# Order of TensorE's pieces, GpSimd's value writes and VectorE's placements in a macaron attention kernel

## The diff under test

TensorE: the value projection is issued tile by tile and the pieces get new places in the four steps of a block; the output projections of a block number 3, 4, 4, 5 instead of 2, 5, 4, 5; dots come ahead of the transpose of the outputs; the value projection waits only for the placement that read its bank, the dots for all of them. GpSimd: one 128-partition write of both row halves becomes two 64-partition writes of the key rows. VectorE: placing the dots no longer waits for GpSimd; the second half is placed in the fourth step instead of the second; the queries' minimum stays first after the first step's outputs. Counts of the semaphores follow.

```diff
@@ -778,9 +778,14 @@
                         pool.wait_ge(sk_ready, 4 * h + (bl + 1))
                         pool.wait_ge(v_raw, 4 * h + (bl + 1))
 
-                        nc.gpsimd.tensor_tensor(addend[r][:, t0:t0 + 4, :, :], vraw[:, :, :].unsqueeze(2).broadcast_to([P, 4, 2, DV]),
-                                                nb_head[r][:, :].unsqueeze(1).unsqueeze(1).broadcast_to([P, 4, 2, DV]),
-                                                ALU.mult).then_inc(c_v, 1)
+                        for half in range(2):
+                            rows = slice(half * SEG, (half + 1) * SEG)
+                            if half:
+                                pool.wait_ge(c_v, 8 * h + (2 * bl + 1))
+                            nc.gpsimd.tensor_tensor(addend[r][rows, t0:t0 + 4, half, :], vraw[rows, :, :],
+                                                    nb_head[r][rows, :].unsqueeze(1).broadcast_to([SEG, 4, DV]),
+                                                    ALU.mult).then_inc(c_v, 1)
+                        pool.wait_ge(c_v, 8 * h + (2 * bl + 2))
 
                     def place_keys(h, r, bl):
                         t0 = first_tile(bl)
...
@@ -872,18 +877,17 @@
                             pe.wait_ge(kt_ready, 4 * h + bl)
                             by_halves(bank[1][:, :], 1).then_inc(k_psum, 1)
 
-                        def v(half):
-                            if half == 0:
-                                pe.wait_ge(c_dot, 16 * h + 4 * bl)
-                            for t in range(2 * half, 2 * half + 2):
-                                tt = (first_tile(bl) + t) * P
-                                for k in range(KC):
-                                    mm = nc.tensor.matmul(bank[2][:, t * P:(t + 1) * P], xnT[:, k, tt:tt + P], wv[r][:, k, :],
-                                                          start=(k == 0), stop=(k == KC - 1))
-                            if half == 1:
+                        def v(t):
+                            if t == 0 and 4 * h + bl:
+                                pe.wait_ge(c_dot, 16 * h + 4 * bl - 2)
+                            tt = (first_tile(bl) + t) * P
+                            for k in range(KC):
+                                mm = nc.tensor.matmul(bank[2][:, t * P:(t + 1) * P], xnT[:, k, tt:tt + P], wv[r][:, k, :],
+                                                      start=(k == 0), stop=(k == KC - 1))
+                            if t == 3:
                                 mm.then_inc(v_psum, 1)
 
-                        return q, k_, lambda: v(0), lambda: v(1)
+                        return q, k_, [lambda t=t: v(t) for t in range(4)]
 
                     def local(h, r, bl):
 
@@ -917,6 +921,8 @@
                             pe.wait_ge(pt_ready, 4 * h + (bl + 1))
                             pe.wait_ge(v_rest, 4 * h + (bl + 1))
                             pe.wait_ge(v_raw, 4 * h + (bl + 1))
+                            if 4 * h + bl:
+                                pe.wait_ge(c_dot, 16 * h + 4 * bl)
                             for j in range(2):
                                 for m in range(2):
                                     for g in range(2):
@@ -974,31 +980,30 @@
                         if c == ROWG - 1:
                             mm.then_inc(wo_psum, 1)
 
-                    WO_AT = ((0, (3, 3)), (2, (1, 1, 2, 3, 3)), (7, (1, 1, 2, 3)), (11, (1, 1, 2, 3, 3)))
-
                     def head(h, r, first=False, last=False):
 
 
                         n = 1 - r
+                        wo_done = 0
                         for bl in range(NBLK):
-                            before, after = [[], [], [], []], [[], [], [], []]
+                            wo_parts = 0 if first else (3, 4, 4, 5)[bl]
+                            wo = [lambda c=wo_done + i: project_out(h - 1, n, c) for i in range(wo_parts)] + [lambda: None] * 5
+                            wo_done += wo_parts
+                            dots = []
                             if not (first and bl == 0) and not (last and bl):
-
-                                after[0].append(local(h + 1, n, bl - 1)[3] if bl else local(h, r, NBLK - 1)[3])
-                            if not last:
-                                q, k, v0, v1 = project(h + 1, n, bl)
+                                dots.append(local(h + 1, n, bl - 1)[3] if bl else local(h, r, NBLK - 1)[3])
+                            if last:
+                                before = [[], [], [wo[0]], [wo[1]]]
+                                after = [dots, [], [], [wo[2], wo[3], wo[4]]]
+                            else:
+                                q, k, v = project(h + 1, n, bl)
                                 keysT, scores, probsT, _ = local(h + 1, n, bl)
-                                before[0].append(q)
-                                before[1].append(k)
-                                before[2].append(scores)
-                                after[2].append(v0)
-                                before[3] += [v1, keysT]
-                                after[3].append(probsT)
-                            if not first:
-                                c0, parts = WO_AT[bl]
-                                for sub in parts:
-                                    after[sub].append(lambda c=c0: project_out(h - 1, n, c))
-                                    c0 += 1
+                                if bl:
+                                    before = [[q], [k], [wo[2], v[0], scores], [v[2], v[3], keysT]]
+                                    after = [dots, [wo[0], wo[1]], [v[1]], [wo[3], wo[4], probsT]]
+                                else:
+                                    before = [[q], [k], [v[2], scores], [wo[0], wo[1], keysT]]
+                                    after = [dots, [v[0], v[1]], [v[3]], [wo[2], probsT]]
                             for sub in range(4):
                                 s = 4 * bl + sub
                                 read(h, r, s)
...
@@ -1006,31 +1011,38 @@
                                     piece()
                                 if s < NSEG - 1:
                                     update(h, r, s)
+                                if sub == 0:
+                                    for piece in after[0]:
+                                        piece()
                                 if s and s % 2 == 0:
                                     transpose_out(h, s // 2 - 1)
                                 elif s == 0 and not first:
                                     transpose_out(h - 1, NSEG // 2 - 1)
-                                for piece in after[sub]:
-                                    piece()
+                                if sub:
+                                    for piece in after[sub]:
+                                        piece()
...
@@ -1212,6 +1224,8 @@
 
                         def row_sum():
                             dve.wait_ge(p_ready, 16 * h + (4 * bl + 4))
+                            if 4 * h + bl:
+                                dve.wait_ge(c_dot, 16 * h + 4 * bl)
                             nc.vector.reciprocal(rr[:, :], rs[:, :]).then_inc(p_rsum, 1)
 
                         return q_min_, k_min_, q_feature, k_feature, rest, row_max, row_sum
@@ -1221,7 +1235,6 @@
                         t0 = first_tile(bl)
                         n = 4 * h + (bl + 1)
                         dve.wait_ge(p_rsum, n)
-                        dve.wait_ge(c_v, n)
                         dve.wait_ge(dot_psum, n)
                         for g in halves:
                             other = slice((1 - g) * SEG, (2 - g) * SEG)
...
@@ -1262,14 +1275,16 @@
                                 q_min_, k_min_, q_feature, k_feature, rest, row_max, row_sum = prep(h + 1, 1 - r, bl, loads)
                             for sub in range(4):
                                 step(h, r, 4 * bl + sub)
+                                if sub == 0 and not last:
+                                    q_min_()
+                                if sub in (0, 3):
+                                    if bl == 0:
+                                        place_dots(h, r, 3, [sub // 3])
+                                    elif not last:
+                                        place_dots(h + 1, 1 - r, bl - 1, [sub // 3])
                                 if not last:
-                                    for piece in ([q_min_], [k_min_, q_feature], [row_max, k_feature], [rest, row_sum])[sub]:
+                                    for piece in ([], [k_min_, q_feature], [row_max, k_feature], [rest, row_sum])[sub]:
                                         piece()
-                                if sub < 2:
-                                    if bl == 0:
-                                        place_dots(h, r, 3, [sub])
-                                    elif not last:
-                                        place_dots(h + 1, 1 - r, bl - 1, [sub])
```

(19 more changed lines are left out.)

## The computation

```python
def step(carry, seg):
    mem, z = carry
    qq, kk, vv = seg
    sigma_q = jax.nn.elu(qq) + 1.0
    scores = jnp.einsum('bhsk,bhtk->bhst', qq, kk) / scale
    scores = jnp.where(causal_mask, scores, -jnp.inf)
    att_dot = jax.nn.softmax(scores, axis=-1) @ vv
    att_mem = sigma_q @ mem / (sigma_q @ z)
    sigma_k = jax.nn.elu(kk) + 1.0
    delta = vv - sigma_k @ mem / (sigma_k @ z)
    mem_new = mem + jnp.einsum('bhsk,bhsv->bhkv', sigma_k, delta)
    z_new = z + sigma_k.sum(axis=-2, keepdims=True).transpose(0, 1, 3, 2)
    att = beta * att_mem + (1.0 - beta) * att_dot
    out = att.reshape(Bsz, SEG, H * DV) @ Wo
    return ((mem_new, z_new), out)
# scan over 16 segments, for all heads; beta = sigmoid(betas)
```

## The kernel as it stood

| what | value |
|---|---|
| time, median of 3 runs | 1438.25 us (1434.38 to 1442.05) |
| profiled execution, its own time | 1447.28 us |
| its span in the profile | 1445.5 us |
| mean granted TensorE clock | 0.906 |
| PE busy | 1164.8 us, 81% |
| PEld busy | 927.9 us, 64% |
| DVE busy | 782.0 us, 54% |
| ACT busy | 569.6 us, 39% |
| POOL busy | 473.3 us, 33% |

### Profiler output for the unedited kernel

How to read it: one execution, slowest core, us unless ns; L and a number is a source line. 1 busy time by engine, 2 the same in 40 slices (tenths; PEclk the granted TensorE clock), 3 DMA queues, 4 the chain that set the end, 5 groups by cost and what they waited for, 6 DMA issues and landing times. The chain is left out here.

```text
span 1445.5 us, 25585 instructions
## 1 busy us (share of the span) xinstructions
PE 1164.8 (81%) x9364; PEld 927.9 (64%) x9364; DVE 782.0 (54%) x2284; ACT 569.6 (39%) x1560; POOL 473.3 (33%) x590
## 2 busy tenths in 40 slices
PE   5985553377999999999999999999999873996664
PEld 4553232356788888888888888888888652553332
DVE  6741111645766667766766766676676425841111
ACT  3111111434555555555555555555555322101111
POOL 0122222023444444444444444444434310012222
PEclk9997666678999999999999999999999996997766
DMA  9739993400000000000000000000000208629993
GB/s 269 186 106 279 227 225 71 145 0 16 14 4 20 20 2 20 20 1 19 20 2 20 20 1 20 20 1 19 20 1 5 63 5 235 186 91 243 273 257 74
DMA packets 98913, 116.25 MB, mean 80 GB/s; under 512 B 5600, under 2 KB 94704, under 8 KB 98544
## 3 DMA queue, kind: packets, MB, share of 16 engines
q1 hardware_dynamic: 89968, 93.76, 26.2%
q0 software_dynamic: 8832, 21.01, 5.4%
HBM read 98.99 MB, written 15.76 MB: 79 GB/s over the span
## 5 line engine op out<-in xcount | busy, mean ns | idle before, releaser
L1085 ACT COPY mem<-bank 128x258 f32<-128x258 f32 x240 | 90.1, 376 | 351.9 <-PE bank L952 332.0
L781 POOL TENSOR_TENSOR addend<-vraw,nb_head 128x1024 f32<-128x1024 f32 x64 | 152.4, 2382 | 181.8 <-ACT vraw L1071 181.8
L952 PE MATMUL bank<-outs,pad 128*128 128x129 f32 x960 | 153.8, 282 | 45.6 <-DVE outs L1247 45.6
L952 PEld LDWEIGHTS bank<-outs,pad 128*128 128x128 f32 x960 | 131.6, 191 | 70.6 <-issue 49.3
L942 PE MATMUL bank<-mem,sg_kq 128*128 128x129 f32 x1024 | 167.5, 286 | 10.9 <-ACT mem L1085 10.9
L806 POOL COPY outs<-outs 64x256 f32<-64x256 f32 x128 | 50.5, 394 | 373.4 <-DVE outs L1247 373.4
L942 PEld LDWEIGHTS bank<-mem,sg_kq 128*128 128x128 f32 x1024 | 145.4, 192 | 38.0 <-ACT mem L1085 19.9
L1247 DVE SCALAR_TENSOR_TENSOR outs<-bank,rden,addend 128x128 f32<-128x128 f32 x512 | 156.4, 347 | 9.3 <-DVE rden L1242 0.3
L881 PE MATMUL bank<-wv,xnT 128*128 128x128 f32 x1024 | 137.8, 279 | 6.0 <-DVE addend L1230 6.0
L798 POOL TENSOR_TENSOR pad<-neg_sk,own_half 128x256 f32<-128x256 f32 x240 | 142.1, 609 | 0.0
L1230 DVE TENSOR_TENSOR addend<-bank,rr 64x256 f32<-64x256 f32 x256 | 107.4, 419 | 62.7 <-PE bank L924 43.4
(11 more groups left out here) (156 smaller groups left out, 2110.7 us busy)
## 6 DMA issues: line engine op xcount, KB each, us to landing
wg<-in_w_gate SPq DMA_DIRECT2D x32, 704.0 KB, 10.9
wu<-in_w_up SPq DMA_DIRECT2D x32, 704.0 KB, 12.8
wd<-in_w_down SPq DMA_DIRECT2D x32, 384.0 KB, 12.7
wd<-in_w_down SPq DMA_DIRECT2D x32, 320.0 KB, 14.1
dispatch_table<-xw POOLq DMA_DIRECT2D x2, 2560.0 KB, 12.6
x_sb<-in_x SPq DMA_DIRECT2D x4, 512.0 KB, 7.2
tok_row<-slot_tokens POOLq DMA_DIRECT2D x2, 1024.0 KB, 6.5
ffn_sum<-x_sb POOLq DMA_DIRECT2D x4, 512.0 KB, 3.5
```

The source lines that it names most:

```text
L781: nc.gpsimd.tensor_tensor(addend[r][:, t0:t0 + 4, :, :], vraw[:, :, :].unsqueeze(2).broadcast_to([P, 4, 2, DV]), nb_head[r][:, :].unsqueez ...
L952: mm = nc.tensor.matmul(bank[4][:, b * BM:b * BM + MV], pad[s % PADS][:, b, :], outs[s % 4][:, b, :], start=(s == 0 and b == 0), stop=True ...
L1085: nc.scalar.copy(mem[:, :, :], bank[4][:, :].rearrange("p (b c) -> p b c", c=BM)[:, :, 0:MV]).then_inc(mem_ready, 1)
```

## A guess before measuring

The prediction took a nearly full TensorE and the memory recurrence (read, divide, update, copy back) as the limits of the head loop. 1438 - 24 (blocks) - 1 (last head, first projections) is 1413; it took 1414 us, range 1401 to 1431.

## On the chip

The edit saved 2.9% of the run time.

| | before | after |
|---|---|---|
| time, median | 1440.15 us (1434.38 to 1449.14, 4 runs) | 1401.49 us (1399.12 to 1404.87, 4 runs) |
| ratio, 95% interval | | 0.9709 (0.967 to 0.9748) |
| profiled execution, its span | 1445.5 us | 1397.3 us |
| mean granted clock | 0.906 | 0.912 |
| first expert FFN up to the first projection | 280.7 us | 268.8 us |

The two profiled spans differ by 48.2 us, the medians by 38.7; the quotient of the two medians, 0.9731, lies inside the interval of the ratio. The first FFN, which the change does not touch, took 11.9 us less in the second profile. It took 268.8 to 272.3 us in the profiles of the change and of all six experiments, so the 280.7 us belong to this one execution of the kernel before. The three attention rows give 5.1 + 32.2 + 1.1 = 38.4 us.

What follows compares the result with a forecast made beforehand.

Steps and rivals of the forecast that it cites:

- TensorE is nearly full, and the slack is the update's wait for the outputs in each block: Head loop: 94.42 of 100 us are matmuls; the update waits 28.8 us for the outputs, once in each of 52 blocks.
- The third step is long because only the scores stand between read and update: Third step of a block: 4.18 us against 3.3 for a quarter block; update idles 0.66 us, later pieces delay the next read.
- a danger: VectorE's longer third and fourth steps stall TensorE by 0.8 us a block, giving 1450 us; chance of slower 0.07.
- a third step of 4.18 us: Example block before the change: third read at 731.02 us, next at 735.20, where a quarter block would be 3.3 us.
- The price per block: Each block: fillers ahead of the third update remove nearly all of 28.8/52 = 0.55 us plus some pushes, about 0.6 us.
- About 0.6 us a block won, 0.2 us lost to the copy of the transposed probabilities, 24 us net in 60 blocks: Head blocks: 0.6 us less idle, 0.2 us new stall behind the read; net 0.4 us in 60 blocks, 24 us.
- The first projections and the last head give 1 us: Ahead of the first head and in the last head: may give 1 us together.
- The last head: Last head: part of the 1 us it may give together with the first projections.
- VectorE's wait for GpSimd is off TensorE's path, count 0: Placing dots: no longer waiting for GpSimd frees VectorE by 12.0 us, off TensorE's path, counted as 0.
- The later placement delays the values' product and stalls TensorE: VectorE's 0.86 us placement ahead of the values' product makes dots, keys' transpose and copies late: 0.8 us a block, 1450 us.
- GpSimd's two halves take about the same time: GpSimd's write: two halves are the same 1024 elements a partition in total, so about the same time, off the path.
- 24 + 1 us: Forecast saving: 24 us net from 60 blocks, 1 us from the last head and first projections; 1438 becomes 1413 us.

## Review

### Why the prediction was wrong in size, and where it was right

The main cause of the measured 38.7 us: in the third step of each block VectorE did a 0.86 us placement of dots before that step's division, while TensorE had only the scores to do before its update. The update so began 1.77 us after the read, with 0.54 us of idle time, in three of a head's four blocks, and 1.9 us after it in the other. The change removes this twice over, by moving the placement to the fourth step and by putting an output projection and a value tile ahead of the update. Undoing both, with the rest of the change kept, brought heads of 53.23 us back (53.24 before) and 1433.84 us, a ratio of 0.9937; undoing TensorE's order alone left the ratio at 0.9773, undoing the placement alone at 0.9736, against 0.9709 for the whole change. With the change left out but for one cure, the later placement saves 26 and TensorE's order 29 of the 32.2 us that the heads gained. The granted clock was 1.00 in the middle heads of every kernel, so it has no part in this.

Step by step:

- "TensorE is nearly full, and the slack is the update's wait for the outputs in each block": right. From 460 to 1100 us that wait fell from 26.4 us in 48 blocks to 2.3 us, and the modelled busy time rose from 94.42 to 99.79 of 100 us.
- "The third step is long because only the scores stand between read and update": half of it, and the step that failed as an explanation. The division itself was late. It started 1.06 us after the read behind the placement, and 0.64 us after it once the placement was moved, with TensorE's order untouched; that alone took a head from 53.24 to 51.54 us. The prediction named VectorE's order only as a danger. Its example, a third step of 4.18 us, was also no common one: in the other blocks of the middle heads that step takes 3.5 to 3.8 us. The price per block came from the sum of all waits and did not suffer by this.
- "About 0.6 us a block won, 0.2 us lost to the copy of the transposed probabilities, 24 us net in 60 blocks": the mis-sized term of the sum. Measured 32.2 us, 0.54 a block (0.51 in a middle head, more in the first two). The new stall is there, but smaller: the queries' first weight load follows the start of the read's by 0.67 us, where the kernel before had 0.52 us (means of 48 blocks), so 0.15 us. The win is 0.66 us a block in a middle head.
- "The first projections and the last head give 1 us": the other mis-sized term. Ahead of the first head 5.1 us came. GpSimd's half writes account for 2.6 to 2.8 of them: three kernels with the halves, and other parts undone, took 56.4 to 56.6 us there, and all four with the single write 59.1 or 59.2. The wait of the value projection for the placement, which fell from 2.0 us to 1.07 us three times, was not what counted, since it fell to 1.10 us with the single write too and the stretch stayed at 59.2. What fits in size is a small VectorE instruction ahead of the softmax: the scaling of the row maxima, 0.17 us long in the heads, took 1.51, 0.57, 0.57 and 1.36 us in the kernel before and ended each time 0.02 to 0.03 us after GpSimd's write. With the halves that instruction ended right after the first of them and took 0.36 to 0.41 us, 2.5 us less in all. The other 2.3 us are not shown to be the change's: the three kernels with the halves at 56.4 to 56.6 us have the same code as the change up to the first read. The granted clock also differed (0.72 to 0.79 in the 20 us slices from 280 to 340 us of the profile before, 0.89 to 0.91 in those from 280 to 320 us after it, and as low as 0.69 in a slice of one of those three).
- "The last head", of the same term: it took 43.5 us before and 42.4 after, but 39.9 to 46.2 in the kernels with parts undone, at granted clocks of 0.78 to 1.00, so its 1.1 us can be put down to nothing.
- "VectorE's wait for GpSimd is off TensorE's path, count 0": right in the heads. With the single write put back it grew from 12.0 to 35.2 us in 49 blocks, and a head took 51.29 us instead of 51.20. VectorE was late by up to 0.9 us, and TensorE had the next keys' projection to do meanwhile.
- "The later placement delays the values' product and stalls TensorE": it did not. The dots that need the product come behind the queries' projection and the update.
- "GpSimd's two halves take about the same time": nearly, 2 x 1277 = 2554 ns for 2382.

So 24 + 1 us was forecast and 32.2 + 5.1 + 1.1 came in the traces: faster, as said, but by 2.9% (2.7% by the medians) and not 1.7%. The median, 1401.49 us, lies at the very edge of the range from 1401; taken from its ratio, 0.9709 x 1438.25 = 1396 us, it lies below it.

That VectorE takes its instructions in order is what makes a placement in the second step a matter of the third. The Trainium skill says so in "PSUM — Partial Sum Buffer", section "Engine vs sequencer instructions": the queues of ScalarE, VectorE and GpSimd are strictly first in, first out. The trace agrees: in the kernel before a placement ended at 745.96 and the division began at 746.00, 0.04 us later, though the read that it divides by had begun at 744.93.

Not settled: how the last 3 us of the heads divide. With one part undone each kernel lay 2 to 5 us above the change in the profiled heads, and with the placement back the median was the same as the change's within 0.3 us; executions of one kernel scatter by more. With TensorE's old order a little idle time stays ahead of each third update even after the placement is moved, 0.12 us; the new order has none there, but pays the 0.15 us at the start of the block.

### What to carry to other kernels

For each step of a recurrence, list what stands between its link operations on every engine: a short operation queued on VectorE ahead of the division can be the delay that the trace books as TensorE's wait for the outputs. Two cures of one delay do not add up; undo each alone and then both before giving either the credit. Once the fullest engine has no idle time left (here 99.8 of 100 us), the places of pieces on the other engines, and their waits for each other, hardly matter: 35 us of VectorE waiting for GpSimd cost a head 0.1 us.

### What the runs showed of the hardware

A GpSimd product of 64 partitions x 512 elements took 1277 ns, one of 128 partitions x 1024 elements 2382 ns, and another, of 128 x 256, 608 ns. That is 2.5, 2.3 and 2.4 ns for each element of a partition: the time goes with these, and using half the partitions saves nothing. The 1105 ns between the first two, for 512 elements, are 2.16 ns an element. The Trainium skill, "GPSIMD Engine Reference", section "3.1 Elementwise — side-by-side cycle accounting", puts a product of two inputs at about 2.6 cycles an element; at the 1.2 GHz that it gives for the engine that is, as an estimate, 2.17 ns, and the difference of these two rows agrees.

While GpSimd's write runs, one small VectorE instruction does not finish. Ahead of the first head, in the kernel before:

```profile
290.08 2.38 POOL L781 TENSOR_TENSOR addend<-vraw,nb_head 128x1024 f32<-128x1024 f32 x1 [37.89 <-ACT vraw L1071]
...
290.97 1.51 DVE L1211 TENSOR_SCALAR sh<-mx 128x4 f32<-128x4 f32 x1
```

and in the changed one, where the first half of the write ends at 279.63:

```profile
278.36 2.62 POOL L785 TENSOR_TENSOR addend<-vraw,nb_head 64x512 f32<-64x512 f32 x2 [37.06 <-ACT vraw L1083]
...
279.25 0.41 DVE L1223 TENSOR_SCALAR sh<-mx 128x4 f32<-128x4 f32 x1
```

The median of this instruction is 0.17 us. Two VectorE instructions just before it, at 290.06 and 290.52, took their usual 0.42 us beside the same write, so it is not every instruction that is held up; what sets them apart is not shown by these runs.

With next to no other work the recurrence steps in 2.60 us, as in this step of the last head of the kernel before, which holds only a transpose of the outputs besides (reads in its timeline):

```profile
1173.03 0.71 PE L942 MATMUL bank<-mem,sg_kq 128*128 128x129 f32 x4
...
1175.63 0.71 PE L942 MATMUL bank<-mem,sg_kq 128*128 128x129 f32 x4 [0.25 <-ACT mem L1085]
```

In a middle head of the change a step takes 51.20 / 16 = 3.20 us, so there the matmuls set the pace and not the recurrence.
